# A gated attention and expert block on eight cores: high parts from casting DMAs, GpSimd idle during routing, low parts on VectorE

## The chip, the cores and the metric

One Trainium2 chip, all eight of its cores. Each core runs the same program on its own eighth of the tokens; the cores exchange nothing. The metric is the device time of the slowest core, in microseconds (us). The engines are TensorE (PE), VectorE (DVE), ScalarE (ACT), GpSimd (POOL) and SyncE (SP). SP, ACT and POOL can issue DMAs.

## The reference, cut to what matters

4096 tokens of 128 values go through two gated residual steps:

```
q, k, v  = layernorm(x) @ Wq + bq, ctx @ Wk + bk, ctx @ Wv + bv    # one head of 8 columns
scores   = layernorm_over_keys(q @ k.T / sqrt(128))                # 64 sequences of 64 tokens
head     = softmax(scores + mask * -1e-32) @ v
x        = x + tanh(g0) * (tile(head, 16) @ Wout + bout)

xf       = layernorm(x)
score    = sigmoid(xf @ router_w.T)                                # 64 experts in 8 groups
sfc      = score + correction_bias
groups   : the 4 of 8 with the largest sum of their top two sfc
experts  : the top 8 of sfc * group mask
weight   = score[expert] / (their sum + 1e-20) * 2.5
routed   = sum over experts of weight * (relu(xf @ up[e]) ** 2 @ down[e])     # 64 columns an expert
shared   = relu(xf @ shared_up) ** 2 @ shared_down                            # 256 columns
out      = x + tanh(g1) * (routed + shared)
```

All is float32. The choice of experts hangs on small differences, so products must keep float32's accuracy.

## The kernel before, in words

Each core holds 512 tokens (NT = 4 tiles of 128) and all weights. The experts' columns and the shared ones form 34 units of 128 columns, the first two being the shared ones; two units are a pair, so there are 17 pairs (j = 0 to 16). No expert is skipped: all units are multiplied, and a token's weight for an expert that it doesn't use is zero.

A product of float32 quality is made of three faster ones. An operand is split into a high part (a cast to fp32r) and a low part (what is left), and high x high, low x high and high x low are summed in PSUM. So the up weights have up_hi and up_lo, the down weights dn_hi and dn_lo, the tokens x_hi and x_lo, and the gated activations of a pair g_hi and g_lo. The pairs in FULL (before: the first and the last) are multiplied by their down weights in plain float32 instead, which needs no split.

The stages:

1. *Front.* The attention of each pair of sequences, in small steps that hand over between PE, DVE, ACT and POOL: keys (L795), queries (y, L802), transposes to kg and qT (L814 to L823), scores su (L830), their deviation by a power on POOL (sigma, L407), the normalised scores z (L606), exponentials (L469), p_n (L615), the attention products (L865). mT, m2 and vw are the products of the output weights that go with it. keep_warm (L783) are products on constants, with WARM saying how many stand at five places. Then x_hi, x_lo, x_sq, the sums of squares, rstd2 (a power on POOL) and the logits of routing (L642).
2. *Splitting the weights.* ACT and DVE cast pieces of up to up_hi (L347), POOL and once DVE subtract for up_lo (L352); POOL casts dn by DMAs from SBUF to SBUF (L412) and subtracts for dn_lo (L364).
3. *Up products.* AHEAD pairs are multiplied ahead of any down product (L889, L890, L895). A pair's result lies in one of three PSUM slots; ACT takes it out with relu(j) (L498) into the tile act_t[j] and squares it there (square(j), L502). After product 9 (ROUTED_WEIGHTS) stand the transposes of the routing weights (L968).
4. *Routing.* A chain of 26 numbered steps on DVE (L685 to L747), each waiting for the one before, and then comb (L750), the weights for each unit.
5. *Down products.* For each pair DVE multiplies by the weights (gated(j), L650 or L652); DVE or ACT makes g_hi (L660, L509), DVE or POOL makes g_lo (L667, L431), PE adds four products with g_hi (L929, L930) and two with g_lo (L933) to the sum in PSUM. g_hi and g_lo each have NG_T = 5 tiles, so a tile is free again once the down product five pairs earlier is done. The remaining up products stand between down products (UP_AFTER). The last pair goes to PSUM banks of its own (L912), and DVE adds all up (L766, L772).

The order on each engine is written by hand; an engine works through its list and waits at semaphores. act_t[j] takes the tiles of own (OWN of them) first, and then the storage of weights that are no longer needed: relu(j) of the first pair that lies in up_raw waits until all pieces of up_lo are made.

## Time and profile before

| | |
|---|---|
| time, median of 3 runs | 103.54 us (103.5 to 103.74) |
| span of the profiled execution, page (core 4) | 99.7 us |
| spans of its cores | 97.6 to 100.5 us (core 3) |
| time of the profiled execution itself | not on the page; the times nearest are the runs above |
| busy share: PE, DVE, ACT, POOL | 77%, 81%, 49%, 54% |
| DMA | 7.77 MB, mean 78 GB/s |

A span runs from the first to the last instruction of a core; the time of a run also holds what lies around it. A busy share is a mean over stages with different limits, so it doesn't say what a stage waits for. The rows below are of core 3, whose span is the longest.

### The profile page before, as it was taken

The numbers are of one execution on the slowest core, as the hardware profiler recorded it, in microseconds if no ns is written. First come the engines' busy times: TensorE is split into PE (matmuls) and PEld (weight loads), VectorE is DVE, ScalarE is ACT, GpSimd is POOL, SyncE is SP. The second block draws the span as 40 slices with busy tenths as digits, with TensorE's granted clock in tenths as the row PEclk, the third lists the DMA queues.
The fourth block names the chain that finished last, engine by engine and source line by source line (L and its number), as shares of the span: only waits on it lengthen the run. The fifth ranks groups of instructions, "written<-read, shape, count | busy, mean of one in ns | idle before, by whom it ended". The sixth has DMA issues, their size and how long they took to land.

```text
span 99.7 us, 1074 instructions; the slowest of 8 cores (97.6 to 100.5 us)
## 1 busy us (share of the span) xinstructions
PE 76.6 (77%) x330; PEld 57.2 (57%) x330; DVE 80.9 (81%) x142; ACT 48.6 (49%) x68; POOL 53.5 (54%) x45
## 2 busy tenths in 40 slices
PE   6949998579999999600199999999279696049990
PEld 2328747159888888300187876888068484037860
DVE  5151339989959999989999999999999999999051
ACT  5020162626059899960004699968729945204000
POOL 6004008329499999600008999543996770884000
PEclk9995569976999999995555999999999999755999
DMA  2799999950007940000000000000000000000003
GB/s 13 143 287 268 315 286 351 337 204 7 3 0 263 362 164 0 3 0 0 0 7 0 0 0 0 0 0 0 0 0 0 0 0 0 0 0 0 0 0 105
DMA packets 2884, 7.77 MB, mean 78 GB/s; under 512 B 576, under 2 KB 1216, under 8 KB 2880
## 3 DMA queue, kind: packets, MB, share of 16 engines
q1 hardware_dynamic: 2448, 5.75, 19.4%
q0 software_dynamic: 432, 1.97, 5.3%
q8 instruction: 2, 0.03, 0.2%
q14 instruction: 2, 0.02, 0.1%
HBM read 5.49 MB, written 0.26 MB: 58 GB/s over the span
## 4 chain that ended last, share of the span: by engine, by line
PE 40%; DVE 33%; issue 13%; ACT 6%; DMA 5%; SPq 1%; DVEq 0%
DMA ctxT<-in_ctxT 5%; DVE logit L685 5%; DVE z_s L678 5%; PE banks L933 4%; PE banks L889 4%; DVE up_raw L652 4%; PE banks L890 4%; PE banks L865 3%; PE banks L929 3%; PE banks L930 3%; ACT own L502 3%; PE banks L895 3%; PE banks L783 2%; PE banks L802 2%; DVE score L687 2%
## 5 line engine op out<-in xcount | busy, mean ns | idle before, releaser
L431 POOL TENSOR_TENSOR g_lo<-own,g_hi 128x1024 fp32r<-128x1024 f32 x5 | 12.9, 2583 | 12.8 <-DVE g_hi L660 11.7
L933 PE MATMUL banks<-g_lo,dn_hi 128*128 128x512 f32 x30 | 10.6, 436 | 8.0 <-DVE g_lo L667 8.0
L889 PE MATMUL banks<-x_hi,up_hi 128*128 128x512 f32 x34 | 14.7, 432 | 0.0
L890 PE MATMUL banks<-x_hi,up_lo 128*128 128x512 f32 x34 | 14.2, 418 | 0.0
L895 PE MATMUL banks<-x_lo,up_hi 128*128 128x512 f32 x34 | 14.0, 418 | 0.0
L929 PE MATMUL banks<-g_hi,dn_hi 128*128 128x512 f32 x30 | 12.8, 427 | 0.0
L930 PE MATMUL banks<-g_hi,dn_lo 128*128 128x512 f32 x30 | 12.2, 408 | 0.0
L933 PEld LDWEIGHTS banks<-g_lo,dn_hi 128*128 128x128 f32 x30 | 5.9, 206 | 10.4 <-DVE g_lo L667 9.3
L352 POOL TENSOR_TENSOR up_lo<-up_raw,up_hi 128x512 fp32r<-128x512 f32 (+1 forms) x7 | 9.8, 1405 | 3.5 <-DVE up_hi L347 3.5
L364 POOL TENSOR_TENSOR dn_lo<-dn_raw,dn_hi 128x512 fp32r<-128x512 f32 (+1 forms) x8 | 10.7, 1360 | 0.0
L431 POOL TENSOR_TENSOR g_lo<-up_raw,g_hi 128x1024 fp32r<-128x1024 f32 x3 | 8.7, 2914 | 3.6 <-ACT g_hi L509 2.8
L502 ACT ACTIVATE own<-own 128x1024 f32<-128x1024 f32 x10 | 10.5, 1066 | 0.0
L498 ACT ACTIVATE own<-banks 128x1024 f32<-128x1024 f32 x10 | 10.1, 1022 | 0.4 <-PE banks L895 0.3
L652 DVE TENSOR_TENSOR own<-own,banks 128x1024 f32<-128x1024 f32 x8 | 9.5, 1208 | 0.0
L660 DVE CAST g_hi<-own 128x1024 fp32r<-128x1024 f32 x5 | 9.0, 1798 | 0.2
L498 ACT ACTIVATE up_raw<-banks 128x1024 f32<-128x1024 f32 x4 | 4.1, 1052 | 9.1 <-PE banks L895 9.1
L889 PEld LDWEIGHTS banks<-x_hi,up_hi 128*128 128x128 f32 x34 | 7.0, 207 | 1.4
L890 PEld LDWEIGHTS banks<-x_hi,up_lo 128*128 128x128 f32 x34 | 7.0, 205 | 1.4
L895 PEld LDWEIGHTS banks<-x_lo,up_hi 128*128 128x128 f32 x34 | 6.9, 205 | 1.6
L667 DVE TENSOR_TENSOR g_lo<-own,g_hi 128x1024 fp32r<-128x1024 f32 x3 | 7.5, 2512 | 0.0
L783 PE MATMUL banks<-const-bfloat16-1.0 128*32 128x512 bf16 x16 | 6.9, 568 | 0.8 <-PEq L1039 0.8
L968 PE MATMUL banks<-ident,vw 128*128 128x128 f32 x4 | 1.1, 431 | 8.0 <-DVE vw L750 8.0
(164 smaller groups left out, 156.2 us busy)
## 6 DMA issues: line engine op xcount, KB each, us to landing
dn_raw<-in_dn SPq DMA_DIRECT2D x3, 640.0 KB, 13.3
dn_hi<-dn_raw POOLq DMA_DIRECT2D x3, 640.0 KB, 3.2
up_raw<-in_up SPq DMA_DIRECT2D x3, 512.0 KB, 8.3
up_raw<-in_up SPq DMA_DIRECT2D x1, 640.0 KB, 10.9
x_s<-in_x_tok SPq DMA_DIRECT2D x1, 256.0 KB, 4.9
ctxT<-in_ctxT SPq DMA_DIRECT2D x1, 256.0 KB, 5.0
xT<-in_xT SPq DMA_DIRECT2D x1, 256.0 KB, 5.4
dn_raw<-in_dn SPq DMA_DIRECT2D x2, 128.0 KB, 13.8
```

Source lines behind the costliest of these rows:

```text
L352: eng.tensor_tensor(up_lo[:, UP_PIECES[p], :], up_raw[:, UP_PIECES[p], :], up_hi[:, UP_PIECES[p], :].bitcast(F32), ALU.subtract).then_inc( ...
L364: eng.tensor_tensor(dn_lo[:, at, :], dn_raw[:, DN_PIECES[p], :], dn_hi[:, at, :].bitcast(F32), ALU.subtract).then_inc(s_dnlo[p], 1)
L431: pool.tensor_tensor(g_lo[j % NG_T][:], act_t[j], g_hi[j % NG_T][:].bitcast(F32), ALU.subtract).then_inc(s_lo_pool, 1)
L498: act.activation(act_t[j], h_ps[SLOT_OF[j]], ACT.Relu).then_inc(s_relu, 1)
L502: act.activation(act_t[j], act_t[j], ACT.Square).then_inc(s_sq, 1)
L652: dve.tensor_tensor(act_t[j], act_t[j], weight.unsqueeze(1).to_broadcast([P, PAIR, NTOK]), ALU.mult).then_inc(s_g[j], PAIR)
L889: pe.matmul(h, up_hi[:, i, :], x_hi[:], start=True, stop=False)
L890: pe.matmul(h, up_lo[:, i, :], x_hi[:], start=False, stop=False)
L895: ins = pe.matmul(h, up_hi[:, i, :], x_lo[:], start=False, stop=True)
L929: pe.matmul(o_ps, dn_hi[:, i - SPLIT.start, :], hi, start=False, stop=False)
L930: pe.matmul(o_ps, dn_lo[:, i - SPLIT.start, :], hi, start=False, stop=False)
L933: ins = pe.matmul(o_ps, dn_hi[:, i - SPLIT.start, :], g_lo[j % NG_T][:, k, :], start=False, stop=(i == SPLIT.stop - 1))
```

## The change

- The high parts of up and dn come from DMAs that cast on the way from HBM, issued by POOL; up_raw and dn_raw are still loaded by SP. No engine casts up any more.
- The high parts of the gated activations, g_hi, are casting DMAs from SBUF to SBUF, issued by POOL: one for each of the 12 split pairs. All 12 g_lo are on DVE, LO_LAG = 3 pairs behind gated(j).
- Between rstd2 and the end of comb POOL waits (for s_comb). What it did there comes later: up_lo from piece 5 on, the casts of dn, dn_lo. Piece 4 of up_lo goes to DVE, ahead of logit.
- FULL_FIRST is 4: pairs 0 to 3 have plain float32 down products. AHEAD is 14. The down products go in plain order.
- Routing: one sigmoid on ACT in place of an exponential, an addition and a reciprocal; the step w_sumE goes, and its two constants move to a column of w_sel and to rsq_s; comb is four instructions, one for each tile.
- Front: ctxT and pb are loaded through ACT's queue; the up weights wait for ctxT. PE takes the keys' centring ahead of y and mT behind the scores; two of the keep_warm places become empty, and one gets three more. ACT copies m2. q_n, qgq, the exponentials and their sums lie in PSUM. x_lo comes before x_sq. The second half of the attention products (into the sum of the output) stands behind up product 1.
- OWN is 10, so relu(10) is the first one that waits for all pieces of up_lo; no tile lies in dn_raw any more.

```diff
-FULL_FIRST = 1
+FULL_FIRST = 4
...
-UP_CHUNKS = cuts(0, 24, 8) + [slice(24, NU)]
+UP_CHUNKS = cuts(0, 8, 4) + cuts(8, 24, 8) + [slice(24, NU)]
...
-AHEAD = 13
-DOWN_ORDER = [1, 0] + list(range(2, NPAIR))
-UP_AFTER = {1: 13, 3: 14, 5: 15, 7: 16}
+AHEAD = 14
+UP_AFTER = {1: 14, 2: 15, 3: 16}
...
-WARM = [8, 3, 1, 1, 3]
-DN_EARLY = 6
+WARM = [8, 6, 1, 0, 0]
+UP_LO_EARLY = 4
+LO_LAG = 3
 NG_T = 5
-OWN = 7
+OWN = 10
...
         up_tiles = raw_tiles(up_raw, 0, NU)
-        tiles = [own[:, i] for i in range(OWN)] + up_tiles + raw_tiles(dn_raw, SPLIT.start, SPLIT.stop)
+        tiles = [own[:, i] for i in range(OWN)] + up_tiles
...
+        p_e = [bank[:, 256:256 + 2 * SEQ].rearrange("p (t k) -> p t k", k=SEQ) for bank in (bkA, o_ps)]
+        den = [bank[:, 192:192 + 2] for bank in (bkA, o_ps)]
...
         @block.sync
         def _(sp):
-            for dst, src, s in ((pa_s, pa, l_pa), (x_s, x_tok, l_x), (ctxT, ctxT_in, l_ctx), (xT, xT_in, l_xT),
-                                (pb_s, pb, l_pb), (mask_u8, mask, l_mask)):
+            for dst, src, s in ((pa_s, pa, l_pa), (x_s, x_tok, l_x), (xT, xT_in, l_xT), (mask_u8, mask, l_mask)):
                 sp.dma_start(dst[:], src).then_inc(s, 16)
+
+            sp.wait_ge(l_ctx, 16)
             for c, units in enumerate(UP_CHUNKS):
                 sp.dma_start(up_raw[:, units, :], up[:, units, :]).then_inc(l_up[c], 16)
...
+            def up_high(c):
+
+                pool.dma_start(up_hi[:, UP_CHUNKS[c], :], up[:, UP_CHUNKS[c], :]).then_inc(l_uphi[c], 16)
+
+            pool.wait_ge(l_ctx, 16)
+            up_high(0)
+            up_high(1)
+            up_low(pool, 0)
+            up_high(2)
+            up_high(3)
 
             pool.wait_ge(s_var, 1)
             pool.tensor_tensor(sigma[:], var_s[:], pos_half[:], ALU.pow).then_inc(s_sigma, 1)
 
-            def dn_high(c):
-
-                pool.wait_ge(l_dn[c], 16)
-                pool.dma_start(dn_hi[:, split(DN_CHUNKS[c]), :], dn_raw[:, DN_CHUNKS[c], :]).then_inc(s_dnhi[c], 16)
-
-            for p in range(1, 5):
+            pool.wait_ge(s_rz, 1)
+            up_high(4)
+            for p in range(1, UP_LO_EARLY):
                 up_low(pool, p)
 
             pool.wait_ge(s_v2, 1)
             pool.tensor_tensor(rstd2[:], v2[:], neg_half[:], ALU.pow).then_inc(s_rstd2, 1)
-            for p in range(5, len(UP_PIECES)):
+
+            pool.wait_ge(s_comb, NT)
+            up_low(pool, UP_LO_EARLY + 1)
+            for c, units in enumerate(DN_CHUNKS):
+                pool.dma_start(dn_hi[:, split(units), :], dn[:, units, :]).then_inc(l_dnhi[c], 16)
+            for p in range(UP_LO_EARLY + 2, len(UP_PIECES)):
                 up_low(pool, p)
-                if p - 5 < len(DN_CHUNKS):
-                    dn_high(p - 5)
-
...
+            def high(j):
+
+                pool.wait_ge(s_g[j], PAIR)
+                split_tile_free(pool, j)
+                pool.dma_start(g_hi[j % NG_T][:], act_t[j]).then_inc(l_ghi[j], 16)
+
+            done = 0
             for j in range(FULL_FIRST, NPAIR - FULL_LAST):
-                if j not in LO_DVE:
-                    high_part(pool, j)
-                    split_tile_free(pool, j)
-                    pool.tensor_tensor(g_lo[j % NG_T][:], act_t[j], g_hi[j % NG_T][:].bitcast(F32),
-                                       ALU.subtract).then_inc(s_lo_pool, 1)
-                    if late:
-                        dn_low(pool, late.pop(0))
+                while done < len(DN_PIECES) and done <= 2 * (j - FULL_FIRST) + 1:
+                    dn_low(pool, done)
+                    done += 1
+                high(j)
...
+            for dst, src, s in ((ctxT, ctxT_in, l_ctx), (pb_s, pb, l_pb)):
+                act.dma_start(dst[:], src).then_inc(s, 16)
             act.preload_act_table_set("exp_and_others")
 
 
...
             act.copy(kg[:], kg_ps).then_inc(s_kg, 1)
 
+            act.wait_ge(s_qTp, 1)
+            act.copy(qT[:], qT_ps).then_inc(s_qT, 1)
             act.wait_ge(s_mTp, 1)
             act.wait_ge(s_tg, 1)
             act.activation(mT[:, 0:H], mT_ps[:, 0:H], ACT.Copy, scale=tg[:, 0:1]).then_inc(s_mT, 1)
-            act.wait_ge(s_qTp, 1)
-            act.copy(qT[:], qT_ps).then_inc(s_qT, 1)
+            act.wait_ge(s_m2p, 1)
+            act.copy(m2[:], m2_ps).then_inc(s_m2, 1)
             act.copy(rw_hi[:], par("rwT")).then_inc(s_rwhi, 1)
-            up_high(act, act.copy, 0)
-            up_high(act, act.copy, 1)
 
...
                 act.wait_ge(s_z, t + 1)
-                act.activation(p_s[:, t, :], z_s[:, t, :], ACT.Exp, accum_out=den[:, t:t + 1]).then_inc(s_p, 1)
+                act.activation(p_e[t // 2][:, t % 2, :], z_s[:, t, :], ACT.Exp,
+                               accum_out=den[t // 2][:, t % 2:t % 2 + 1]).then_inc(s_p, 1)
...
                 act.activation(x_hi[:, HALF[i]], x2h_ps[i], ACT.Identity, bias=bias_c[:]).then_inc(s_xhi, 1)
             for i in range(2):
+                act.wait_ge(s_xlo, i + 1)
                 act.activation(x_sq[:, HALF[i]], x2h_ps[i], ACT.Square, bias=bias_c[:]).then_inc(s_xsq, 1)
+
+            act.preload_act_table_set("sigmoid_and_others")
 
...
 
-                    act.wait_ge(s_down, j - len(tiles) + 2)
+                    act.wait_ge(s_down, j - len(tiles) + 1)
...
-            dve.wait_ge(s_mT, 1)
-            dve.tensor_scalar(mT[:, H:H + 1], mT_ps[:, H:H + 1], par("bout"), tg[:, 0:1], ALU.add,
-                              ALU.mult).then_inc(s_mT, 1)
...
+            dve.wait_ge(s_mT, 1)
+            dve.tensor_scalar(mT[:, H:H + 1], mT_ps[:, H:H + 1], par("bout"), tg[:, 0:1], ALU.add,
+                              ALU.mult).then_inc(s_mT, 1)
             dve.wait_ge(s_m2p, 2)
             dve.tensor_copy(bias_c[:], bias_ps).then_inc(s_bias, 1)
             dve.wait_ge(s_rwhi, 1)
             dve.tensor_tensor(rw_lo[:], par("rwT"), rw_hi[:].bitcast(F32), ALU.subtract).then_inc(s_rwlo, 1)
-            up_low(dve, 0)
             dve.wait_ge(s_sigma, 1)
             dve.tensor_scalar(sig_e[:], sigma[:], SIGMA_EPS * float(H) ** 0.5, None, ALU.add).then_inc(s_sige, 1)
...
-            up_high(dve, dve.tensor_copy, 2)
...
-                dve.reciprocal(rden[:, two], den[:, two]).then_inc(s_rden, 1)
+                dve.reciprocal(rden[:, two], den[i]).then_inc(s_rden, 1)
                 dve.wait_ge(s_rden, i + 1)
-                dve.tensor_tensor(p_n[:, two, :], p_s[:, two, :], rden[:, two].unsqueeze(2).to_broadcast([P, 2, SEQ]),
+                dve.tensor_tensor(p_n[:, two, :], p_e[i], rden[:, two].unsqueeze(2).to_broadcast([P, 2, SEQ]),
                                   ALU.mult).then_inc(s_pn, 1)
...
-            up_high(dve, dve.tensor_copy, 3)
-            up_high(dve, dve.tensor_copy, 4)
-            up_high(dve, dve.tensor_copy, 5)
-            up_high(dve, dve.tensor_copy, 6)
...
-                dve.wait_ge(s_xsq, i + 1)
+                dve.wait_ge(s_xhi, i + 1)
...
             dve.tensor_scalar(rsq_g[:], rsq[:], tg[:, 1:2], None, ALU.mult).then_inc(s_rsqg, 1)
-            up_high(dve, dve.tensor_copy, 7)
+            dve.wait_ge(s_rsqg, 1)
+            dve.tensor_scalar(rsq_s[:], rsq_g[:], SCALE, None, ALU.mult).then_inc(s_rsqg, 1)
+            up_low(dve, UP_LO_EARLY)
             dve.wait_ge(s_rstd2, 1)
             dve.wait_ge(s_lg, 1)
...
             def low(j):
-                if j not in LO_DVE or j in FULL:
-                    return
-                high_part(dve, j)
+
+                dve.wait_ge(l_ghi[j], 16)
                 split_tile_free(dve, j)
                 dve.tensor_tensor(g_lo[j % NG_T][:], act_t[j], g_hi[j % NG_T][:].bitcast(F32),
-                                  ALU.subtract).then_inc(s_lo_dve, 1)
...
-            dve.wait_ge(s_el, 1)
-            step(dve.tensor_scalar(e_1[:], e_l[:], 1.0, None, ALU.add))
+            dve.wait_ge(s_score, 1)
+            tt(sfc[:], score[:], par("cb").unsqueeze(1).to_broadcast([P, NT, NE]), ALU.add)
             after(1)
-            step(dve.reciprocal(score[:], e_1[:]))
-            after(2)
-            tt(sfc[:], score[:], par("cb").unsqueeze(1).to_broadcast([P, NT, NE]), ALU.add)
-            after(3)
...
+            dve.wait_ge(s_att, 1)
             tt(masked.rearrange("p t (g c) -> p (t g) c", c=GE), grp,
                gmask[:].unsqueeze(2).to_broadcast([P, NT * NG, GE]), ALU.mult)
...
+            after(19)
+            step(dve.scalar_tensor_tensor(out=w_sel[:, :, 0:NE], in0=rep, scalar=GONE_BELOW, in1=score[:],
+                                          op0=ALU.is_lt, op1=ALU.mult))
...
+            step(dve.tensor_reduce(w_sum[:], w_sel[:], AX.X, ALU.add))
...
+            step(dve.reciprocal(w_inv[:], w_sum[:]))
             after(22)
-            step(dve.tensor_reduce(w_sum[:], w_sel[:], AX.X, ALU.add))
+            dve.wait_ge(s_rsqg, 2)
+            tt(w_all[:], w_inv[:], rsq_s[:], ALU.mult)
             after(23)
-            step(dve.tensor_scalar(w_sumE[:], w_sum[:], 1e-20, 1.0 / SCALE, ALU.add, ALU.mult))
-            after(24)
-            step(dve.reciprocal(w_inv[:], w_sumE[:]))
-            after(25)
-            dve.wait_ge(s_rsqg, 1)
-            tt(w_all[:], w_inv[:], rsq_g[:], ALU.mult)
-            after(26)
-            dve.tensor_tensor(comb, w_sel[:].unsqueeze(2).to_broadcast([P, NT, PER, NE]),
-                              w_all[:].unsqueeze(2).unsqueeze(3).to_broadcast([P, NT, PER, NE]),
-                              ALU.mult).then_inc(s_comb, 1)
+            for t in range(NT):
+                dve.tensor_scalar(comb[:, t], w_sel[:, t:t + 1, 0:NE].to_broadcast([P, PER, NE]), w_all[:, t:t + 1], None,
+                                  ALU.mult).then_inc(s_comb, 1)
 
             dve.wait_ge(s_wsh, 1)
             gated(0)
 
             dve.wait_ge(s_wrtp, 1)
-            for j in range(SHARED, NPAIR + G_LEAD):
+            for j in range(SHARED, NPAIR + LO_LAG):
                 if j < NPAIR:
                     gated(j)
-                    high(j)
-                if SHARED <= j - G_LEAD:
-                    low(j - G_LEAD)
+                if FULL_FIRST <= j - LO_LAG < NPAIR - FULL_LAST:
+                    low(j - LO_LAG)
 
             dve.wait_ge(s_down, NPAIR - 1)
...
-            pe.wait_ge(s_wqc, 1)
-            pe.wait_ge(l_xT, 16)
-            for t in range(NT):
-                ins = pe.matmul(y_ps[:, t, :], xT[:, tile(t)], wq_c[:], start=True, stop=True)
-            ins.then_inc(s_yp, 1)
-
...
             ins.then_inc(s_su, 1)
+
+            pe.wait_ge(l_pb, 16)
+            pe.matmul(mT_ps, par("wout"), pb_s[:, PB["wvT"].start:PB["bv"].stop], start=True, stop=True).then_inc(s_mTp, 1)
...
-            for i in range(2):
-                attention(o_ps[:, HALF[i]], i, slice(H, 2 * H), i == 0, False)
+            def attention_out():
+                for i in range(2):
+                    ins = attention(o_ps[:, HALF[i]], i, slice(H, 2 * H), i == 0, False)
+                ins.then_inc(s_att, 1)
 
...
-                high_part(pe, j)
+                pe.wait_ge(l_ghi[j], 16)
                 for i in units:
                     pe.wait_ge(s_dnlo[index_of(i, DN_PIECES)], 1)
...
-                low_part(pe, j)
+                pe.wait_ge(s_lo, j - FULL_FIRST + 1)
...
-                pe.wait_ge(s_comb, 1)
-
                 pe.wait_ge(s_wsh, 1)
                 for t in range(NT):
+                    pe.wait_ge(s_comb, t + 1)
                     ins = pe.transpose(wrt_ps[:, tile(t)], comb[:, t, :, :].rearrange("p s e -> p (s e)"), ident[:])
...
                 up_product(j)
+                if j == 1:
+                    attention_out()
                 if j == SHARED_WEIGHTS:
                     shared_weights()
                 if j == ROUTED_WEIGHTS:
                     routed_weights()
-            for k, j in enumerate(DOWN_ORDER):
-                if k in UP_AFTER:
-                    up_product(UP_AFTER[k])
+            for j in range(NPAIR):
+                if j in UP_AFTER:
+                    up_product(UP_AFTER[j])
                 down_product(j)
```

## Rows read from the trace of the kernel before

**Rows 1.** Spans of all cores: span, mean granted clock of TensorE.

```profile
core 3: 100.5 us, clock 0.864
```

**Rows 2.** Chain that ended last, core 3: start, length in us, what.

```profile
11.08 0.59 PE banks L811 x2
...
12.94 1.39 PE banks L783 x3
...
17.22 1.17 DVE sig_e L600
...
22.17 3.27 PE banks L865 x16
...
49.68 1.12 PE banks L968 x4
...
95.80 0.46 PE banks L933 x2
96.26 1.74 PE banks L912 x8
98.03 0.35 DVE x_s L772
```

**Rows 3.** Waits, core 3: who, for whom, total us, times, longest.

```profile
PE banks L933 <- DVE g_lo L667: 7.5, 2, 4.2
PE banks L968 <- DVE vw L750: 7.4, 1, 7.4
```

**Rows 4.** Time line, VectorE, 28 to 50 us: start, length, instruction, idle before.

```profile
29.00 0.42 DVE L642 TENSOR_TENSOR logit<-banks,rstd 128x256 f32<-128x256 f32 x1 [0.94 <-PE banks L950]
29.91 4.67 DVE L685 TENSOR_SCALAR logit<-p_s 128x256 f32<-128x256 f32 x1 [0.48 <-ACT p_s L513]
...
42.37 0.21 DVE L678 TENSOR_TENSOR mn<-hi 128x64 f32<-128x64 f32 x1
...
48.94 0.69 DVE L750 TENSOR_TENSOR vw<-w_sel,w_all 128x512 f32<-128x512 f32 x1
```

**Rows 5.** Time line, GpSimd, 28 to 43 us.

```profile
30.28 1.87 POOL L352 TENSOR_TENSOR up_lo<-up_raw,up_hi 128x768 fp32r<-128x768 f32 x1
32.09 0.57 POOL L412 DMA_DIRECT2D dn_hi<-dn_raw  x1
...
33.91 0.57 POOL L412 DMA_DIRECT2D dn_hi<-dn_raw  x1
34.50 7.86 POOL L364 TENSOR_TENSOR dn_lo<-dn_raw,dn_hi 128x512 fp32r<-128x512 f32 x6
```

**Rows 6.** Time line, VectorE, 69 to 93 us.

```profile
69.77 3.37 DVE L667 TENSOR_TENSOR g_lo<-own,g_hi 128x1024 fp32r<-128x1024 f32 x1
73.06 2.34 DVE L652 TENSOR_TENSOR up_raw<-up_raw,banks 128x1024 f32<-128x1024 f32 x2
...
91.04 1.23 DVE L667 TENSOR_TENSOR g_lo<-own,g_hi 128x1024 fp32r<-128x1024 f32 x1
```

**Rows 7.** Stretches, TensorE: length, busy, instructions, clock, DMA share, GB/s.

```profile
14.00:15.00 1.00, 1.00 (x18) 0.50 0.99 347
17.00:18.00 1.00, 1.00 (x6) 1.00 0.92 328
...
90.00:93.00 3.00, 3.00 (x9) 0.50 0.00 0
```

**Rows 8.** DMA issues: KB each, median us from issue to landing.

```profile
dn_hi<-dn_raw POOLq DMA_DIRECT2D x3, 640.0 KB, 3.3
...
xT<-in_xT SPq DMA_DIRECT2D x1, 256.0 KB, 6.6
```

**Rows 9.** Time line, TensorE: the vw products, the last of product 9.

```profile
16.47 1.99 PE L847 MATMUL banks<-m,ctxT_v 128*128 128x256 f32 x8 [0.38 <-DVE m L593]
...
41.87 0.40 PE L895 MATMUL banks<-x_lo,up_hi 128*128 128x512 f32 x1
```

**Rows 10.** Time line, ScalarE: the square of pair 4.

```profile
43.72 1.11 ACT L502 ACTIVATE own<-own 128x1024 f32<-128x1024 f32 x1
```

126 lines of the change are left out of this document (41 added, 85 removed).

## The prediction

> **What bounds the kernel now.** I read the spans of all cores first, then the chain of waits, the list of waits, and the time lines of each engine. All times are of core 3, which has the longest span, 100.5 us [rows 1]. The median of the runs shown, 103.54 us, is 3.04 us more. The page gives no time of the profiled execution beside its span, so I take 3.04 us as what lies around it, and leave it unchanged.
>
> The chain [rows 2] changes hands. Up to 29 us it is a chain of small steps (queries, scores, softmax, second norm). From 29.9 us it is VectorE's routing. TensorE comes in again at 49.68 us with the transposes of the weights, for which it had waited 7.4 us. From there the chain alternates between products and VectorE's low parts, for which TensorE waited twice more, 7.5 us together [rows 3].
>
> Why routing is long is read by laying VectorE beside GpSimd [rows 4, 5]. From 30 to 42 us GpSimd never rests. The first routing step, 128x256, takes 4.67 us and ends 0.1 us after GpSimd's last DMA issue (33.91 + 0.57 = 34.48 us). Once GpSimd's six subtractions are done, at 42.36 us, a 128x64 step takes 0.21 us; logit, 128x256 from PSUM, took 0.42. The late part shows the same: the subtraction g_lo, both inputs in SBUF, takes 3.37 us while GpSimd subtracts, and 1.23 us when it doesn't. The gating product, with one operand in PSUM, takes 1.17 us (2.34 / 2) in the same company [rows 6].
>
> **The change part by part.**
>
> *Routing.* GpSimd waits for the last piece of comb, so nothing of it runs beside routing. From 42.37 us (a step of the max tree, free by then) to the end of comb at 49.63 us [rows 4] are 7.3 us that I keep; w_sumE goes, some 0.2 us. Ahead of them stand what the sum, two 128x128 steps and one 128x64 step take undisturbed: 0.45 + 0.45 + 0.15 us, estimated from the 0.42 us of 128x256 and the 0.21 us of 128x64. The exponential with its + 1 and reciprocal becomes one sigmoid on ScalarE, 0.5 us as between the end of logit (29.42) and L685 (29.91). So comb ends 0.42 + 0.5 + 1.05 + 7.1 = 9.0 us after logit starts, instead of 49.63 - 29.00 = 20.6 us. Not all of these 11.6 us are collected: see the products.
>
> *Front.* Its terms on the chain, against [rows 2]:
> - ctxT and pb go through ScalarE's queue, xT is third on SP, and the up weights wait for ctxT. xT took 6.6 us to land [rows 8]. Bounds: 0.5 us (one issue slot) to 2 us; I take 1.2.
> - The warming products (1.39 us for three, and a fourth) and mT's 0.59 us leave the way to the scores. What they covered, ScalarE's copy of qT, remains: 1.8 us of 2.4.
> - mT comes back behind the scores with its copy on ScalarE: 1.2 us lost. sig_e, 1.17 us beside GpSimd, becomes 0.2, and up_lo goes from VectorE. But bias_c, rw_lo and the copy of rw_hi still stand ahead of sig_e: about nothing is left of these together.
> - p_n reads PSUM, so one wait for GpSimd less: 0.5 us.
> - Half of the 16 attention products (3.27 us) moves behind product 1: 1.6 us, of which 1.1 remain, since x_sq now waits for x_lo.
>
> The sum is 4.6 us. Against it stands the clock. In 14 to 15 us TensorE had 0.50, that is 1.2 GHz, in 17 to 18 us 1.00 [rows 7]. The eight vw products took 1.99 us at the higher level [rows 9]. With the warming products gone TensorE pauses more; at half speed these, the x2h products and the transposes behind would cost some 2.5 us more. Ends: 0 and 4.6 us. I take 3.0, between the two: logit starts at 26.0 us.
>
> GpSimd's own order could spoil this: its up_low(0) waits for a cast from HBM and stands ahead of sigma. With ctxT at 6 us, two issues of 0.6 and 3.3 us to land [rows 8], up_low(0) ends near 12 us, and two more issues near 13.2. sigma is asked for at about 13, and VectorE takes it only behind rw_lo, near 15.5: the cover is 1.3 us. Chunk 3 of up_hi has some 3 MB ahead of it, at 347 GB/s [rows 7] 9 us behind ctxT, and lands at about 21 if the queues share evenly and GpSimd issues it at 13; up_low(4), on VectorE ahead of logit, needs it at about 24.
>
> *Products ahead.* logit started at 29.00 us [rows 4] and product 9 ended at 42.27 us [rows 9]: 13.3 us, nearly all of it pairs of six products of 0.23 us (0.46 / 2 [rows 2]), 1.38 us each. The change adds the attention's second half, eight products at the higher clock, 0.9 us. So product 9 ends at 26.0 + 14.2 = 40.2 us, while comb is there at 35.0. TensorE doesn't wait for routing any more, and 5.2 us of routing's gain become cover. The four transposes took 1.12 us at the lower clock; at the higher one 0.6. They end at 40.8 us, against 50.80 before: 10.0 us gained here.
>
> GpSimd meanwhile, from 35.0: up_low(5) 1.3, three issues 1.8, up_low(6) 1.87, up_low(7) 1.3, from [rows 5] (1.3 is 7.86 / 6): 41.3. Product 12 needs up_low(6) at 43.6, relu(10) all of them at 42.7. No wait.
>
> *From 40.8 us.* Products 10 to 13, four times 1.38, end at 46.3. ScalarE's square(4) ended 2.56 us after product 9 (44.83 - 42.27) [rows 9, 10], so at 42.75; each relu or square then costs 1.05 (that row's 1.11, overlapping the next). relu(13) ends at 47.35, squares 5 and 6 at 49.5. TensorE does down(0) in fp32, 1.73 us like the last pair [rows 2], and product 14, to 49.4; relu(14) and square(7) end at 51.6. Two more such rounds (1.73 + 1.38) bring products 15 and 16 to 52.5 and 55.6, square(8) to 54.65, square(9) to 57.75. VectorE waits for these squares, three to five us in all: gated(9) ends at 58.9, low(6) at 60.1. Then it is full: seven times (1.17 + 1.18) and two lows of 1.18 [rows 6], 18.8 us, to 78.9.
>
> The high parts cost VectorE and ScalarE nothing; they cost GpSimd an issue of 0.6 and land in about 3.3 us, the row of 640 KB taken for 512 KB [rows 8]. low(j) comes three pairs after gated(j), about 6 us: the cover is 2 us. The first, high(4), stands behind two dn_low (2.6 us): GpSimd is there by 43.9, gated(4) ends at 45.6.
>
> Down(3) ends at 57.4, and TensorE catches up with VectorE by pair 8: 1.38 us a pair against VectorE's 2.35. So the last low part ends the chain: two products, 0.46 us or at half the clock 0.92, and the last pair, 1.74 [rows 2] or 3.5; I take 0.7 + 2.6. From the end of the last product (98.03 us) to the end of the span were 2.47 us.
>
> Sum: 78.9 + 0.7 + 2.6 + 2.47 = 84.7 us of span, 15.8 less (10.0 up to the weights, 5.8 behind them); with 3.04 around it **87.7 us**.
>
> **A rule that speaks against it.** The trace shows DMA issues of 0.57 us on GpSimd that weren't stretched [rows 5], but beside a VectorE step that was itself held. The Trainium skill, page "SBUF — State Buffer", warns in its "DVE blocks DMA" trap that a DMA issued by GpSimd gets no descriptors while VectorE holds the port pair that the two share. By it the cast of pair j, issued just as low(j-3) begins, would wait 1.2 us for it, inside the cover, and the sum would stay at 87.7; beyond the cover it is the rival of starved casts below. No row here shows such a wait.
>
> **The rivals.**
> - *Issue and low part hold each other.* VectorE's first routing step did not get in between 32.09 and 32.66 us, while GpSimd only issued a DMA [rows 4, 5]. If each low part waits for the issue that starts with it, 12 times 0.57 us add 6.8: 94.5 us. Against it: that step stood in a queue of GpSimd work, not behind an issue alone.
> - *TensorE's clock falls in the tail.* From pair 8 on it works 1.38 of 2.35 us, and in 90 to 93 us the clock stood at 0.50, behind a wait [rows 7]. Twelve pairs of 2.76 us from 57.4, 3.5 for the last, 2.5 and 3.0: 99.5 us; if only the later pairs are so, 94. Against it: at half the clock TensorE would have no pause, and the products of 95.80 us ran at 0.23 us again.
> - *The front gives all it can.* 4.6 us instead of 3.0, and the tail at the higher clock (1.1 less): 85 us. For and against it speak the clock rows [rows 7].
> - *The other side: starved casts.* If landing takes L instead of 3.3 us, low(j) comes L behind gated(j), with three pairs between, so a pair takes (L + 1.2) / 3 once that passes 2.35, at L = 6. From the first issue at 45.7 twelve pairs and 7 us behind them pass 100.5 us if a pair takes over 4.0 us, that is from L = 10.8 us on; at 12 us it is 52.7 + 12 x 4.4 + 3 = 109 us. For it: waits of 4.7 us between these two engines exist [rows 4]. Against it: 3.3 us measured beside busy engines [rows 8].
> - *The change does nothing,* if a latency chain sets the end whatever routing takes. Against it: the 7.4 and 7.5 us of [rows 3].
>
> **How the numbers follow.** The forecast 0.53 (its own range 84.5 to 91); the front in full 0.17 (85); issue and low part 0.12 (94.5); clock 0.10 (94 to 99.5); starved casts 0.06 (109); nothing 0.02. A difference below 0.3% can't be told from no change here. A range of 83 to 95.5 leaves out the starved casts, nothing, half of the clock case and the far ends of the front. Faster 0.92, same 0.02, slower 0.06.
>
> **What would show it.** Right: VectorE's steps between sigmoid and comb at 0.2 to 0.45 us with no GpSimd row beside them, comb 9 us after logit. No wait of TensorE at the routed weights, whose transposes stand near 40 us. Gated and low in turn without a gap from about 59 us, lows of 1.2 us. Casts landing in 3 to 4 us. Logit between 24.5 and 29 us, with the clock of 12 to 20 us telling which. Wrong: lows of 1.8 us or more beside DMA issues; VectorE waiting for casts past pair 5; waits for up_lo at products 1 to 9; a clock of 0.50 from 60 us on; or TensorE standing at the weights again, which would say that routing isn't bound by GpSimd's company.

## The result, and the profile after

The changed kernel takes 97.75 us (median of four runs, 97.19 to 97.98) against 103.53 (103.5 to 103.74) on the same chip: 0.941 of the time, with a 95% interval of 0.937 to 0.945. It is faster by 5.8 us; the prediction said 15.8. Medians are over all executions of a kernel, while ratios and intervals, here and below, leave out executions in a slower state of the chip, so the two can differ a little. Its profiled execution took 97.7 us with a span of 95.8, so 1.9 us lie around the span, where 3.04 were assumed.

Core spans and mean granted clocks, which answer to [rows 1]; core 0 is the slowest and is read below:

```profile
core 0: 95.8 us, clock 0.855
core 3: 92.9 us, clock 0.890
```

The chain that ended last, core 0, in order of time (start us, us, what), which answers to [rows 2]:

```profile
7.33 0.87 DVE stats L529 x4
8.99 1.01 POOL rstd L379
10.00 9.44 DMA up_hi<-in_up
19.58 1.26 POOL up_lo L325
20.84 1.06 POOL up_hi L383 x2
21.90 1.06 POOL sigma L393
23.41 0.87 DVE z_s L580 x4
...
52.26 0.44 PE banks L926 x4
```

This chain has links that the chain of before did not have: GpSimd computes rstd1, issues two casts, waits 8.3 us for the first to land, subtracts, issues two more, and only then computes sigma, for which the scores wait. The list of waits of the same core (engine, line, waited for: us in total, times, longest) has VectorE standing behind it:

```profile
POOL up_lo L325 <- DMA up_hi<-in_up: 10.0, 2, 8.3
DVE sig_e L574 <- POOL sigma L393: 6.7, 1, 6.7
POOL rstd L379 <- DVE ve L535: 6.4, 1, 6.4
```

VectorE's time line of the same core (start us, us, operation), which answers to [rows 4], has the wait, then routing from logit to the last piece of comb, and then two steps of the late part, which answer to [rows 6]:

```profile
22.99 0.17 DVE L574 TENSOR_SCALAR sig_e<-sigma 128x4 f32<-128x4 f32 x1 [6.73 <-POOL sigma L393]
35.31 0.42 DVE L613 TENSOR_TENSOR logit<-banks,rstd 128x256 f32<-128x256 f32 x1 [2.09 <-PE banks L909]
36.22 0.43 DVE L641 TENSOR_TENSOR z_s<-score,pb_s 128x256 f32<-128x256 f32 x1 [0.48 <-ACT score L494]
43.93 0.88 DVE L709 TENSOR_SCALAR vw<-w_sel,w_all 128x128 f32<-128x128 f32 x4
...
72.00 1.21 DVE L623 TENSOR_TENSOR up_raw<-up_raw,banks 128x1024 f32<-128x1024 f32 x1
73.13 1.22 DVE L630 TENSOR_TENSOR g_lo<-own,g_hi 128x1024 fp32r<-128x1024 f32 x1
```

Routing takes 9.5 us from logit (35.31) to the end of comb (44.81), where it took 20.6, and its first step 0.43 us, where it took 4.67. The low part takes 1.22 us, where it took 3.37 beside GpSimd. These steps came as forecast. Beside the low part of 73.13 us GpSimd issues a cast, and the page has the landing of such casts (DMA, count, size, median us):

```profile
73.50 0.53 POOL L414 DMA_DIRECT2D g_hi<-up_raw  x1 [1.70 <-DVE up_raw L623]
```

```profile
g_hi<-up_raw POOLq DMA_DIRECT2D x4, 512.0 KB, 2.9
```

The clock by stretches of core 0 (stretch, its length, busy time of PE, PEld, DVE, ACT and POOL, granted clock, DMA share, GB/s), which answers to [rows 7]:

```profile
10.00:15.00 5.00, 3.81 (x34) 2.62 (x34) 1.79 (x10) 0.91 (x3) 1.25 (x3) 0.50 0.98 285
20.00:24.00 4.00, 0.46 (x2) 0.00 (x0) 0.94 (x6) 0.28 (x3) 3.28 (x5) 0.93 1.03 349
30.00:35.00 5.00, 5.00 (x23) 4.81 (x23) 1.34 (x5) 1.12 (x1) 1.03 (x1) 0.50 0.00 0
40.00:45.00 5.00, 5.00 (x25) 4.14 (x24) 4.27 (x25) 2.88 (x4) 0.11 (x1) 0.93 0.00 0
```

A granted clock of 1.00 is 2.4 GHz, 0.50 is 1.2 GHz. TensorE has 1.2 GHz from 10 until about 20 us, is granted the higher level in the stretch in which it stands (0.46 us of work in 4), and has 1.2 GHz again until about 40 us, so that the logits and the first products run at half speed. From 45 us on it has 2.4 GHz to the end.

So the front ends 9.3 us later than forecast, the products take 2.7 us longer, and the rest is near the forecast:

| | predicted | after, core 0 |
|---|---|---|
| logit starts | 26.0 | 35.31 |
| logit to the end of comb | 9.0 | 9.5 |
| logit to the end of product 9 | 14.2 | 16.9 |
| transposes of the weights end | 40.8 | 52.7 |
| from there to the end of the span | 43.9 | 43.1 |

Against the kernel before (core 3: the transposes end at 50.8, the span at 100.5) the weights come 1.9 us later, and from there to the end it is 43.1 us instead of 49.7. So the whole gain of 5.8 us lies behind the weights and around the span; what stands ahead of the weights gained nothing in sum.

### The profile page after: what moved, and what is told of

Its sections match the earlier page's. It is cut to its first block, busy times and chain, and to the rows that moved or that the text cites. A ratio compares the mean times of both kernels' runs of the same rounds, so it can differ in the third digit from the quotient of the medians.

```text
span 95.8 us, 1059 instructions; the slowest of 8 cores (92.9 to 95.8 us)
## 1 busy us (share of the span) xinstructions
PE 82.1 (86%) x323; PEld 58.4 (61%) x323; DVE 57.4 (60%) x135; ACT 42.6 (44%) x61; POOL 33.3 (35%) x51
## 4 chain that ended last, share of the span: by engine, by line
PE 50%; DMA 16%; DVE 16%; issue 7%; POOL 5%; ACT 3%; SPq 0%; DVEq 0%; POOLq 0%; ACTq 0%
PE banks L848 10%; DMA up_hi<-in_up 10%; PE banks L854 9%; PE banks L849 9%; DVE g_lo L630 8%; DMA x_s<-in_x_tok 6%; PE banks L880 5%; PE banks L822 4%; DVE own L623 3%; PE banks L871 2%; PE banks L892 2%; PE banks L900 2%; POOL up_lo L325 1%; PE banks L811 1%; POOL up_hi L383 1%
## 5 line engine op out<-in xcount | busy, mean ns | idle before, releaser
L623 DVE TENSOR_TENSOR own<-own,banks 128x1024 f32<-128x1024 f32 x11 | 13.1, 1214 | 5.0 <-ACT own L491 5.0
L487 ACT ACTIVATE own<-banks 128x1024 f32<-128x1024 f32 x13 | 13.1, 1037 | 6.2 <-PE banks L854 6.1
L849 PE MATMUL banks<-x_hi,up_lo 128*128 128x512 f32 x34 | 14.3, 422 | 0.0
L854 PE MATMUL banks<-x_lo,up_hi 128*128 128x512 f32 x34 | 14.3, 427 | 0.0
L491 ACT ACTIVATE own<-own 128x1024 f32<-128x1024 f32 x13 | 13.5, 1062 | 0.0
L888 PE MATMUL banks<-g_hi,dn_hi 128*128 128x512 f32 x24 | 9.9, 412 | 0.0
L889 PE MATMUL banks<-g_hi,dn_lo 128*128 128x512 f32 x24 | 9.5, 397 | 0.0
L414 POOL DMA_DIRECT2D g_hi<-own x8 | 4.3, 543 | 13.0 <-DVE own L623 13.0
L338 POOL TENSOR_TENSOR dn_lo<-dn_raw,dn_hi 128x512 fp32r<-128x512 f32 x6 | 7.6, 1290 | 0.0
L880 PE MATMUL banks<-own,dn_raw 128*128 128x512 f32 x16 | 7.5, 592 | 0.0
L889 PEld LDWEIGHTS banks<-g_hi,dn_lo 128*128 128x128 f32 x24 | 4.5, 188 | 1.3 <-issue 0.2
L888 PEld LDWEIGHTS banks<-g_hi,dn_hi 128*128 128x128 f32 x24 | 4.5, 188 | 1.3 <-issue 0.2
```

The costliest lines, as they stand in the source:

```text
L487: act.activation(act_t[j], h_ps[SLOT_OF[j]], ACT.Relu).then_inc(s_relu, 1)
L491: act.activation(act_t[j], act_t[j], ACT.Square).then_inc(s_sq, 1)
L623: dve.tensor_tensor(act_t[j], act_t[j], weight.unsqueeze(1).to_broadcast([P, PAIR, NTOK]), ALU.mult).then_inc(s_g[j], PAIR)
L849: pe.matmul(h, up_lo[:, i, :], x_hi[:], start=False, stop=False)
L854: ins = pe.matmul(h, up_hi[:, i, :], x_lo[:], start=False, stop=True)
L880: ins = pe.matmul(o_ps, dn_raw[:, i, :], act_t[j][:, k], start=False, stop=False)
```

## The experiments

Each run is given with the kernel before on the same chip; ratios are to that, with 95% intervals. Line numbers shift by one or two between the kernels.

**Where sigma stands, and when the casts are issued.** Theory: VectorE waits for sigma only because GpSimd's list holds it behind up_lo(0), which waits for a cast. Rival: the late landing or the clock delays the front anyway.

```
             up_high(1)
-            up_low(pool, 0)            # now first of the pieces after up_high(4)
             up_high(2)
```

> The changed kernel with GpSimd's list reordered: all four first casts of up, then sigma, and up_low(0) only behind sigma and rz. Theory A (sigma is late because it stands in GpSimd's list behind up_low(0), which waits for a cast that lands at 19.5 us): sigma runs at about 14 instead of 21.9 us, z starts near 16.7 instead of 23.4; then the vw products (to 19.7), the x2h products and the softmax are next, attention starts near 22.5 instead of 26.2, up_low(0) near 20 no longer holds anything, logit at about 31.5 on that core; 3 to 4 us less, some 94 us. If the clock of TensorE also comes up earlier because the wait at 20 to 24 us is gone, up to 2 us more. Rival B (TensorE's half clock in the front sets its end, whatever sigma does): z moves, but logit by less than 1 us; 97 to 98 us.

Measured: 89.75 us against 102.71, ratio 0.873 (0.861 to 0.886). The execution that was profiled took 236.56 us, unlike the other three (89.48 to 89.82), so its trace is not read. The second run leaves sigma where it is and issues the casts ahead of rstd1:

```
+            pool.wait_ge(l_ctx, 16)
+            up_high(0)
+            up_high(1)
             pool.wait_ge(s_ve, 1)      # rstd1 follows
```

> The changed kernel with the first two casts of up issued ahead of rstd1, as soon as ctxT has landed: near 4.7 instead of 10.0 us; all else stays. Theory A1 (a cast issued by GpSimd waits behind SP's plain loads that are already queued, whatever its own size; in 10 to 15 us GpSimd's queue moved one packet): issued at the same time as SP's first up load it gets in among the first, or it waits all the same until SP's queue runs down; in the first case it lands near 8 to 10 us, up_low(0) is done by 11, sigma at 14, and the time falls by 3 to 4 us to 94. In the second it lands at 15 or later, and the time falls by less than 2 us. Rival A2 (a cast from HBM of 256 KB takes 9 to 10 us by itself): it lands near 14, up_low(0) ends near 15.5, sigma near 17.5: about 2.5 us less, 95.

Measured: 89.53 us, ratio 0.868 (0.854 to 0.882). GpSimd's time line of core 0:

```profile
4.55 1.22 POOL L380 DMA_DIRECT2D up_hi<-in_up  x2 [2.00 <-DMA ctxT<-in_ctxT]
7.89 1.04 POOL L387 TENSOR_TENSOR rstd<-ve,neg_half 128x4 f32<-128x4 f32 x1 [2.12 <-DVE ve L536]
12.10 1.26 POOL L325 TENSOR_TENSOR up_lo<-up_raw,up_hi 128x512 fp32r<-128x512 f32 x1 [3.16 <-DMA up_hi<-in_up]
14.47 1.04 POOL L394 TENSOR_TENSOR sigma<-var_s,pos_half 128x4 f32<-128x4 f32 x1
```

sigma is there at 15.5 instead of 22.95, and VectorE's wait for it is 0.5 us instead of 6.7. By the ratios 0.068 (sigma first) and 0.073 (early casts) of the time before, 7.0 and 7.5 us, hung on the order of a few instructions on GpSimd. That is twice what either expectation said. On core 0 of the early casts logit starts at 27.81 instead of 35.31, and the transposes of the weights end at 42.78 instead of 52.7: 7.5 us come from the front, and 2.4 more from the products behind it, which there have 2.4 GHz from about 30 us on instead of 40. Both cures together:

> The changed kernel with both cures of the front: casts 0 and 1 issued ahead of rstd1, and sigma ahead of up_lo(0). Theory A (sigma's place behind the cast is the whole delay, and either cure removes it): no more than the 0.5 us that VectorE still waited for sigma with the casts early, so 88.5 to 89.8 us; z at about 15.5 us, logit at 27 to 28. Rival B (up_lo(0), now behind rz, is late for the first product, whose cover is gone): 90.5 to 92.

Measured: 90.21 us against 103.72, ratio 0.868 (0.838 to 0.899). Either cure gives the whole gain; they don't add. This is what shows the cause.

**Why the cast lands so late.** In the changed kernel the first cast of 256 KB took 9.4 us from its issue. Rivals: the plain loads that SP has queued, or the cast itself. First only the down weights' loads were held:

```
+            sp.wait_ge(l_uphi[3], 16)
             for c, units in enumerate(DN_CHUNKS):
```

> The changed kernel with SP's loads of dn held until cast 3 of up has landed, so that less of SP's queue stands against the casts. Theory A1 (casts wait for SP's queue): SP's up loads, 2.2 MB, are through at about 12 to 13 us, cast 0 lands at about 13.5 instead of 19.5, sigma at about 16 instead of 21.9; time 3 to 5 us less, 93 to 95. The dn loads come after 20 us and are needed from 50 us on, so they cost nothing. Rival A2 (the cast is slow by itself): cast 0 still lands near 19, and the time stays at 97 to 98.

Measured: 95.44 us against 102.71, ratio 0.927 (0.912 to 0.942): 1.4% less than the change, a smaller gain than the theory's. The casts took 7.5 us instead of 10.4 (medians of two), and VectorE still waited 5.1 us for sigma. Then, with both cures, the up weights' loads were held too:

```
-            sp.wait_ge(l_ctx, 16)
+            sp.wait_ge(l_uphi[1], 16)
             for c, units in enumerate(UP_CHUNKS):
```

> The changed kernel with both cures of the front, and SP's plain loads of the up weights (4.25 MB with the down weights behind them) held until cast 1 has landed, so that the two casts of 256 KB have only the loads of x, xT, the mask and pb beside them. Theory A (the casts are late because the loads queued by SP are served first): each lands in 3 to 4.5 us instead of 7.5 to 9.4. Rival B (the casts themselves take that long from HBM at this point): 7 us or more again. The time is not the point of this run; the loads come later, so it may be 2 to 5 us longer than with both cures.

The DMA issues on core 0 of the changed kernel, of the run with the early casts, which issues at the same time but doesn't hold the loads, and of this one (DMA, count, size, median us to landing):

```profile
up_hi<-in_up POOLq DMA_DIRECT2D x2, 256.0 KB, 10.4
```

```profile
up_hi<-in_up POOLq DMA_DIRECT2D x2, 256.0 KB, 8.3
```

```profile
up_hi<-in_up POOLq DMA_DIRECT2D x2, 256.0 KB, 4.2
```

Packets, MB and share of the 16 engines by queue on core 0 (q1 is SP's, q0 GpSimd's), just behind the issue of the two casts: the changed kernel from 10 to 15 us, then the early casts and this run, both from 4.5 to 8 us.

```profile
q1 hardware_dynamic: 361, 1.42, 97.4%
q0 software_dynamic: 1, 0.00, 0.2%
```

```profile
q1 hardware_dynamic: 524, 0.73, 82.2%
q0 software_dynamic: 3, 0.01, 1.1%
```

```profile
q1 hardware_dynamic: 408, 0.51, 43.3%
q0 software_dynamic: 205, 0.39, 37.6%
```

With the up weights' loads queued by SP, GpSimd's casts move one packet in 5 us, or 3 in 3.5 us; with only the loads of x, xT, the mask and pb there, 205 in 3.5 us. So most of the landing time comes from SP's loads, not from the cast. It is a late start more than a slow transfer: from 15 to 19.5 us of the changed kernel GpSimd's queue moves 230 packets beside 257 of SP's. Why it starts late, no run shows. But the total no longer hangs on the landing once sigma doesn't wait. The run gave 89.02 us; timed again beside the early casts:

> The run with casts 0 and 1 issued ahead of rstd1 once more, on the chip of the next three, as their base: 88.8 to 90.2 us, as before. It stands 1.8 us above the 87.7 us of the prediction; the next two ask whether TensorE's clock is that remainder.

> The kernel with both cures and SP's plain loads held until cast 1 has landed, timed in five rounds: as the base within 0.8 us (its one run gave 89.0), if the landing of the first two casts no longer decides once sigma does not wait for them; 1.5 us or more below the base if it does.

Measured, against 103.08: 89.5 us with the early casts, 89.55 with the loads held, ratio 0.867 (0.857 to 0.876) for the latter. No difference.

**What GpSimd's rest is worth.** The change's rest was taken out (`pool.wait_ge(s_comb, NT)` removed), and put alone into the kernel before (`pool.wait_ge(s_comb, 1)` behind rstd2).

> The changed kernel without GpSimd's wait for comb: up_low 5 to 7, the casts of dn and two dn_low run right behind rstd2, beside routing. Theory (VectorE's steps are held while GpSimd subtracts, and comb has a cover of 7.4 us, from 44.8 to product 9's end at 52.3): routing takes 15 to 18 us instead of 9.5, comb ends at 51 to 53 us, and the time changes by 0 to 1 us (97.5 to 98.7), because the cover takes nearly all of it. Rival (the rest is what the change gains by): routing's 8 us appear in the time, 103 to 106. Other rival (VectorE isn't held by GpSimd): routing stays at 9.5 us.

> The kernel before, with one wait added: GpSimd rests from rstd2 until the first piece of comb is there, so its last three up_lo, the dn_hi issues and the dn_lo subtractions come after routing. Theory A (routing is held by GpSimd's company in the kernel before too): comb ends about 9.5 to 12 us after logit instead of 20.6, the wait of 7.4 us at the routed weights goes, and since product 9 ended at 42.3 us the weights end near 43.5 to 44 instead of 50.8. What GpSimd puts off (4.5 us of up_lo, 1.7 of issues, 7.9 of dn_lo) is done at about 53 us and takes some of it back: 97 to 100 us. Rival B (what is put off is then missed just as long, or routing is a latency chain): 102 to 104.5 us.

Without the rest: 97.16 us against 102.71, ratio 0.945 (0.936 to 0.954), the same as with it. The company is felt, as these rows of VectorE and of GpSimd (core 6) show:

```profile
35.85 1.91 DVE L640 TENSOR_TENSOR z_s<-score,pb_s 128x256 f32<-128x256 f32 x1 [0.48 <-ACT score L493]
37.79 1.25 DVE L640 TENSOR_TENSOR hi<-z_s 128x128 f32<-128x128 f32 x1
```

```profile
35.60 3.29 POOL L325 TENSOR_TENSOR up_lo<-up_raw,up_hi 128x768 fp32r<-128x768 f32 x2
```

The first step takes 1.91 us instead of 0.43, and comb ends at 48.78, 13.8 us behind logit (34.94) instead of 9.5 (15 to 18 were expected). But TensorE is still at product 9, and the transposes stand at 51.46: the 4.3 us fall into the cover of the products.

The rest alone in the kernel before gave 106.39 us (105.19 to 108.03) against 103.72 (102.43 to 104.38): not faster, its lowest above the highest of before. Routing did become short, 11.4 us (27.97 to 39.39), and the transposes of the weights came at 41.07 instead of 49.68 [rows 2]. So 61.6 us follow the start of the transposes instead of 50.8 [rows 2]. Its waits (core 4) have part of the answer:

```profile
POOL up_lo L352 <- DVE vw L751: 12.2, 1, 12.2
ACT up_raw L499 <- POOL up_lo L352: 6.4, 1, 6.4
PE banks L890 <- ACT up_raw L499: 5.0, 1, 5.0
```

GpSimd rests 12.2 us, its pieces of up_lo come late, the relu whose tile lies in up_raw waits for them, and TensorE 5.0 us for the relu. Another part is VectorE's: the three low parts that read own, first here and then in the kernel before, both from the page of core 4 (operation, count, busy us, mean ns, idle before):

```profile
L668 DVE TENSOR_TENSOR g_lo<-own,g_hi 128x1024 fp32r<-128x1024 f32 x3 | 14.5, 4840 | 0.6 <-ACT g_hi L510 0.6
```

```profile
L667 DVE TENSOR_TENSOR g_lo<-own,g_hi 128x1024 fp32r<-128x1024 f32 x3 | 7.5, 2512 | 0.0
```

One of them takes 9.90 us (57.31 to 67.21), beside subtractions of GpSimd from 57.13 to 66.13. The company that was kept from routing was met again in the low parts. Theory A held for routing and fell for the time; how the 10.8 us divide, the run doesn't tell.

**What the casts of the tail are worth.** The high parts were copied by VectorE ahead of each low part, on the base of the early casts:

```
-                pool.dma_start(g_hi[j % NG_T][:], act_t[j]).then_inc(l_ghi[j], 16)
+                dve.tensor_copy(g_hi[j % NG_T][:], act_t[j]).then_inc(l_ghi[j], 16)
```

> The changed kernel with casts 0 and 1 issued ahead of rstd1, and the twelve high parts g_hi copied by VectorE right ahead of each low part, instead of cast by DMAs that GpSimd issues. Theory A (the tail is VectorE's, so what the casts take from it is on the path): a copy of 128x1024 undisturbed took 0.69 us; nine to twelve of these beside VectorE's full stretch are 6 to 8.5 us: 95.5 to 98 us against about 89.5. Rival B (the casts hide as much time as they save): 89 to 92 us.

Measured: 96.35 us against 104.04, ratio 0.923 (0.910 to 0.935). Against its base's 0.868 that is 0.055 of the time before, 5.7 us; the bare medians, from two chips, differ by 6.8. VectorE (core 1):

```profile
63.85 1.21 DVE L622 TENSOR_TENSOR up_raw<-up_raw,banks 128x1024 f32<-128x1024 f32 x1
64.98 0.69 DVE L629 CAST g_hi<-own 128x1024 fp32r<-128x1024 f32 x1
65.70 1.23 DVE L631 TENSOR_TENSOR g_lo<-own,g_hi 128x1024 fp32r<-128x1024 f32 x1
```

A pair takes 3.0 us there instead of 2.27 (72.00 to 74.26 in the changed kernel). The tail is VectorE's, and most of what the DMAs take from it (twelve copies of 0.69 us) comes off the time, as theory A had it.

**The 1.8 to 2.5 us that are left.** With the front cured the kernel takes 89.5 to 90.2 us, not 87.7. Is that the low clock of 10 to 20 us? Three runs put warming products back: four at the scores (on the base of sigma first), one in each pause up to 15 us, and these with four more up to 24 us (both on the base of the early casts).

> The changed kernel with sigma ahead of up_lo(0), and with the four warming products at the scores put back (1 ahead of the query transpose, 3 ahead of the scores). Theory A (the low clock of 10 to 20 us costs more than these products): granted clock 1.00 where the vw products run, which take about 2.0 us instead of 3.8, and logits at 0.11 instead of 0.21 each; 1.4 us of warming against 1.8 + 1.2 us and more: 87.5 to 89.5 us. Rival B (the clock stays at 0.50 anyway, as TensorE still pauses between the steps): 90.5 to 91.5 us, 1.4 us more than without.

> As the base, with one warming product put in each of the five pauses of 0.24 to 0.46 us that TensorE makes between 9.4 and 14.7 us (ahead of the waits for the keys, the queries and their copy, mT and m2). Theory A (it is these pauses that keep the clock at 0.50, and the clock is the remainder): granted clock 1.00 by 15 us as in the kernel before, vw products near 2.0 us instead of 3.8, logit 1 to 2 us earlier, 87.5 to 88.7 us. Rival B (the clock does not answer, as with the four products at the scores): the products of 0.43 us overshoot the pauses a little, 0 to 1 us longer than the base.

> As the run before, and one warming product each in the four pauses of 0.36 to 0.56 us between 20 and 24 us (ahead of both halves of the attention, the first up product and the sums of squares), behind which the clock fell to 0.50 at 26 us. Theory A: the clock stays at 1.00 from there to the products, product 9 ends 1 to 2 us earlier than in the run before: 86 to 88 us. Rival B: as the run before or up to 1 us more.

Measured: 91.22 us (0.885, 0.872 to 0.898), 90.38 (0.879, 0.872 to 0.886) and 90.15 us, against 89.75, 89.5 and 89.5 for their bases: none is faster. In the first, the clock of the slowest core (core 2) did not answer:

```profile
14.00:18.00 4.00, 3.54 (x25) 2.09 (x23) 0.82 (x4) 0.42 (x2) 1.03 (x1) 0.50 0.99 271
```

In the second, core 2 did get 2.4 GHz from 10 to 15 us (clock 1.00), but 1.2 GHz from 20 to 32 (0.50), and its span of 87.7 us is among the two longest: the low stretch had only moved. In the last, one core of eight kept 2.4 GHz throughout, beside a core of the same die that didn't:

```profile
core 2: 88.2 us, clock 0.903
core 3: 84.8 us, clock 1.000
```

Their logits start nearly together (28.65 and 28.04), and the transposes behind product 9 start at 44.53 and 40.17: 15.9 us of products against 12.1. I read these 3.8 us as the clock's, but a few warming products don't buy the higher level for all eight cores, and the slowest sets the time. The same spread lies in the run with both cures:

```profile
core 2: 88.2 us, clock 0.901
core 3: 84.3 us, clock 0.939
```

Core 3 has logit at 24.95, the transposes' end at 41.28 and a span of 84.3, close to the forecast's 26.0, 40.8 and 84.7; core 2 is 3.9 us later at the transposes and at the end. Of these, 1.7 us are there when x lands (5.60 against 7.33), the rest comes between x and the transposes. I read that rest as the clock: by stretches of 1 us core 2 has 0.50 from 10 to 19 and 27 to 33 us, core 3 from 12 to 18 and 25 to 28. Which core gets which, and why, stays open.

**What bounds the kernel now.** In the run with the early casts VectorE still waited 6.3 us for squares. Three orders were tried: the weights' transposes behind product 7, all 17 up products ahead, and both of these with seven early squares.

> As the run with both cures, and the transposes of the routed weights behind product 7 instead of product 9. comb is there some 5 us before product 9 ends, so the weights come about 3 us earlier. Theory A (from the weights on VectorE is full, and sets the end): 86 to 87.5 us. Rival B (the squares on ScalarE set when the gated products can run): within 0.7 us of the run with both cures.

> The changed kernel with casts 0 and 1 issued ahead of rstd1, and with all 17 up products ahead of the down products instead of 14. In the run with the early casts VectorE waited 6.3 us for squares between 47 and 61 us, because relu(14) to relu(16) and the squares behind them waited for products that stand between down products. Theory A (this order of TensorE and ScalarE sets the tail): the squares follow at 1.05 us each from about 47 us, VectorE is full from there: 85 to 87.5 us against about 89.5. Rival B (VectorE's 27 steps of 1.2 us, or the weights, set the end whatever the order): 89 to 90.5 us. Rival C (down(0), now 4 us later, is missed): 91 or more.

> As the run before, with the routed weights' transposes behind product 7 instead of 9 and seven squares early instead of five, so that VectorE has work from about 39 us. Theory A (VectorE's steps are the bound once their inputs come in time): another 1 to 2.5 us less, 83.5 to 86 us. Rival B (the early squares push the relus back and the products wait for their banks): as the run before or up to 1.5 us more.

Measured: 90.35 us (0.869, 0.834 to 0.904), 97.31 (0.931, 0.920 to 0.943) and 93.83 (0.900, 0.892 to 0.909). The first is its rival B: VectorE got the weights earlier and then waited 7.4 us for squares instead of 5.0. The second's waits and ScalarE's time line (core 4):

```profile
DVE own L624 <- ACT own L492: 12.4, 1, 12.4
```

```profile
55.43 1.02 ACT L488 ACTIVATE own<-banks 128x1024 f32<-128x1024 f32 x1 [4.93 <-PE banks L881]
```

relu(14) writes the tile of pair 0 again, so it has to wait for down(0), and in this order the squares 5 to 16 stand behind relu(16) in ScalarE's list. My theory had priced the order and missed that there are 14 tiles for 17 pairs; its rival C (down(0) is missed, 91 us or more) came. The third wins back 3.5 us of that, far from the 83.5 to 86 us expected. None of the three beats the early casts, so the best version run is the changed kernel with either cure, at about 89.5 us.

## Why the prediction missed, step by step

- *Routing* was right: 9.5 us against 9.0, without a GpSimd row beside it. Of the 11.1 us by which routing got shorter, GpSimd's rest is 4.3 (13.8 us without it), and it was not needed for the time: comb is there 7.4 us before product 9 ends (44.81 against 52.26; the prediction had 5.2), which hides the 4.3. With the early casts the cover is 5.1 us (37.11 against 42.25); there the rest was not taken out.
- *The front* failed, at "GpSimd's own order could spoil this ... the cover is 1.3 us". Both of its times were wrong. The issue was put at ctxT (6 us); the kernel has rstd1 ahead of the casts, and that waits for x and its statistics, so that the casts went out at 10.0, though ctxT was there at 4.5. The landing was put at 3.3 us, from a cast of 640 KB [rows 8] that met no queued loads; it took 9.4. A cover of 1.3 us became a wait of 6.7. The prediction did count SP's loads for chunk 3, 9 us of them, and did not apply the same count to chunk 0.
- *The clock* was seen and undersized. Its price up to logit was put at 2.5 us, but the front's 4.6 was cut to 3.0, by 1.6 only; the products behind logit were priced at the higher level, 14.2 us, and took 16.9. With the wait for sigma gone they take 12.6 to 16.8 us over the cores of the early casts and of both cures (14.3 and 16.8 in the slowest), and 12.1 in the one core at 2.4 GHz. So the 14.2 was itself some 2 us long for that clock, and by luck this hid part of the miss.
- *The products as cover* for routing were right in kind: TensorE didn't wait for routing.
- *The tail* was right, also inside: gated(9) ends 18.2 us behind the weights (18.1 forecast), VectorE waits 5.0 us for squares (three to five), the last low part ends at 37.5 (38.1), the span at 43.1 (43.9). The price of the high parts on VectorE, 5.7 us, is shown by the run that put them there.
- *The rivals of the tail* did not come. Issues of 0.53 us beside the low parts stretched neither (1.22 us), against the rival of issue and low part; casts landed in 2.9 us, against the starved ones; and the clock was 1.00 from 45 us on, against a falling one. The Trainium skill's page "SBUF — State Buffer", trap "DVE blocks DMA", has a GpSimd DMA wait while a VectorE step in a 2-port mode holds the ports that the two share. No run here shows such a wait in the tail; whether the steps there are of that kind, no row tells.
- *What lies around the span* was 1.9 us instead of 3.04, a gain of 1.1 that the sum didn't have. The 3.04 joined a median to another execution's span; executions of the kernel before with both on record have 2.4 to 3.2, the four of the changed kernel 1.8 to 1.9. Why it has less is not shown.

The balance: +9.3 at logit, +2.6 behind it up to the weights, -0.8 in the tail, -1.1 around the span give the 10.0 us between 87.7 and 97.7. The casts' place on GpSimd is 7.0 to 7.5 us of this by the two cures. With the early casts (profiled execution, 88.79 us, core 0) the same balance is +1.8 at logit, +0.2 up to the weights, +0.3 in the tail, -1.2 around the span. I read what is left as the slowest core's clock and the landing of its first loads; that comes from cores side by side and not from a kernel that removes it.

## What to carry to other kernels

When a step is put ahead of a wait in an engine's list, write down for everything behind it who needs it and when, and price the wait from a transfer that met the same queued loads, not from one that ran alone. A part of a change that makes one stage shorter is worth only what its cover leaves over: GpSimd's rest shortened routing in both kernels and was worth nothing in either, while moving the high parts off VectorE, which sets the tail, was worth most of what it weighed. With eight cores the slowest counts, so a term that depends on the granted clock has to be taken from the worst core.

## What the runs showed of the hardware

A casting DMA issued by GpSimd behind SP's queued loads moved 1 packet in the first 5 us beside 361 of SP's, then 230 in 4.5 us beside 257, and landed after 9.4 us. Issued early, two such casts landed after 8.3 us (median), and after 4.2 with the up weights' loads held. The Trainium skill, page "DMA: Bandwidth & Descriptors", section "Anatomy of one DMA — SWDGE (gpsimd) path", gives 2.0 us plus the bytes at 436 GB/s, an estimate of 3.2 us for 512 KB and 2.6 for 256 KB: the casts of 512 KB within SBUF, at 2.9 us, come near it; the casts from HBM at the start don't, and there the measurement decides.

TensorE was granted 2.4 GHz in a stretch in which it hardly worked (0.46 us of 4, clock 0.93) and 1.2 GHz in the stretches of full work behind it (5.00 us of 5, clock 0.50), until about 40 us. In the run with all warming products two cores of one die, with the same program at the same time, ran at 0.903 and 1.000 over the span.

VectorE's steps on SBUF are held beside GpSimd's subtractions: 128x256 took 1.91 us instead of 0.43, and one of 128x1024 9.90 us beside subtractions that ran one behind the other for 9 us, against 1.22 alone. A gating product with one operand in PSUM took 1.21 us beside them in the same run.
